# A chunk's 576 down columns split as 512 and 64 instead of 256 and 320

**Profile.** One profiled execution on the slowest core, in us unless ns is written; L12 is line 12 of the kernel. 1 busy time (PEld: TensorE's weight loads), 2 busy tenths in 40 slices (PEclk: granted clock), 3 DMA queues, 4 the chain that ended last, 5 costly groups with the idle time before them and its releaser, 6 DMA issues.

```text
span 925.0 us, 15560 instructions
## 1 busy us (share of the span) xinstructions
PE 892.5 (96%) x4968; PEld 805.5 (87%) x4968; DVE 648.0 (70%) x1195; ACT 370.1 (40%) x691; POOL 446.1 (48%) x423
## 2 busy tenths in 40 slices
PE   8799899999999999999999999499999999999996
PEld 7687788888888888888888888499999999999996
DVE  5767878678678678678678677556666666666664
ACT  5535334334334334334334333433443443443441
POOL 4344345345346345345245244356666666666640
PEclk9899999999999999999999999799999999999998
DMA  8564654554654554654554555677677677677661
GB/s 298 172 202 128 205 160 125 177 153 122 185 155 117 178 155 125 185 157 117 173 167 117 181 161 152 182 189 197 187 198 186 187 195 188 187 195 188 187 171 46
DMA packets 112568, 156.21 MB, mean 169 GB/s; under 512 B 28608, under 2 KB 82496, under 8 KB 112544
## 3 DMA queue, kind: packets, MB, share of 16 engines
q1 hardware_dynamic: 88992, 81.98, 30.1%
q0 software_dynamic: 23552, 73.95, 29.0%
HBM read 124.42 MB, written 31.46 MB: 169 GB/s over the span
## 4 chain that ended last, share of the span: by engine, by line
PE 89%; DMA 3%; DVE 3%; POOL 2%; issue 2%; ACT 1%; SPq 0%; DVEq 0%; ACTq 0%; POOLq 0%
PE ps L1267 30%; PE ps L1144 11%; PE ps L1146 11%; PE ps L1145 11%; PE ps L1174 5%; PE ps L1176 5%; PE ps L1175 5%; PE ps L1205 4%; PE ps L1206 4%; POOL raw L487 2%; DMA s_raw<-in_w_down 1%; DMA raw<-in_b_all,row 1%; PE ps L1290 1%; PE ps L1278 1%; PE ps L1292 1%
## 5 line engine op out<-in xcount | busy, mean ns | idle before, releaser
L487 POOL DMA_INDIRECT raw<-in_b_all,row x96 | 107.1, 1115 | 259.7 <-DVE b_gu L807 245.4
L1144 PE MATMUL ps<-wgu_hi,xt_hi 128*128 128x480 f32 (+2 forms) x544 | 204.1, 375 | 5.4 <-DVE wgu_lo L780 5.4
L1146 PE MATMUL ps<-wgu_hi,xt_lo 128*128 128x480 f32 (+2 forms) x544 | 204.0, 375 | 0.0
L1145 PE MATMUL ps<-wgu_lo,xt_hi 128*128 128x480 f32 (+2 forms) x544 | 203.5, 374 | 0.0
L487 POOL DMA_INDIRECT raw<-in_agu_all,row x128 | 138.4, 1081 | 56.2 <-issue 53.5
L487 POOL DMA_INDIRECT raw<-in_ad_all,row x128 | 132.8, 1038 | 44.4 <-issue 39.8
L807 DVE SCALAR_TENSOR_TENSOR b_gu<-raw,of_lo,b_gu 128x1024 fp32r<-128x1024 f32 (+2 forms) x96 | 109.7, 1170 | 54.4 <-ACT b_gu L557 54.4
L557 ACT ACTIVATE b_gu<-raw 128x1024 fp32r<-128x1024 f32 (+2 forms) x96 | 91.1, 966 | 103.2 <-DMA raw<-in_b_all,row 103.0
L1144 PEld LDWEIGHTS ps<-wgu_hi,xt_hi 128*128 128x128 f32 x544 | 102.5, 188 | 21.2 <-issue 6.2
L1145 PEld LDWEIGHTS ps<-wgu_lo,xt_hi 128*128 128x128 f32 x544 | 102.5, 188 | 15.7
L1146 PEld LDWEIGHTS ps<-wgu_hi,xt_lo 128*128 128x128 f32 x544 | 102.4, 188 | 14.5
(11 more groups left out here) (129 smaller groups left out, 1833.6 us busy)
## 6 DMA issues: line engine op xcount, KB each, us to landing
turned<-blocks SPq DMA_DIRECT2D x64, 256.0 KB
raw<-turned SPq DMA_DIRECT2D x64, 176.0 KB, 4.1
sums<-turned SPq DMA_DIRECT2D x64, 176.0 KB, 4.3
raw<-in_x_cols SPq DMA_DIRECT2D x16, 512.0 KB, 4.9
act_sb<-in_x_rows SPq DMA_DIRECT2D x32, 256.0 KB
out<-act_sb SPq DMA_DIRECT2D x32, 256.0 KB, 2.6
turned<-blocks SPq DMA_DIRECT2D x32, 192.0 KB
sums<-in_w_gu SPq DMA_DIRECT2D x9, 256.0 KB, 4.7
```

What stands on the lines that cost most here:

```text
L487: return nc.gpsimd.indirect_dma_start(to, None, rows, bass.IndirectOffsetOnAxis(at, 0)).then_inc(sem, 16)
L1144: nc.tensor.matmul(ps, x_hi, w_hi, start=(c == 0), stop=False)
L1145: nc.tensor.matmul(ps, x_hi, w_lo, start=False, stop=False)
L1146: last = nc.tensor.matmul(ps, x_lo, w_hi, start=False, stop=(with_a and c == HC - 1))
```

**Starting point.**

| what | before |
|---|---|
| time, median of 3 runs | 927.15 us (926.75 to 929.46) |
| the profiled execution | 927.07 us, its span 925.0 us |
| TensorE matmuls busy | 892.5 us, 96% of the span, 4968 instructions |
| TensorE weight loads | 805.5 us, 4968 instructions |
| VectorE / ScalarE / GpSimd busy | 648.0 / 370.1 / 446.1 us |
| mean granted TensorE clock | 0.984 |
| second pass | from 596.8 us to the end |

**Computes.**

```python
def lora_add(base, inp, A, B):              # A, B picked by lora_indices
    t = jnp.einsum('bri,bni->bnr', A[idx], inp)
    return base + jnp.einsum('bor,bnr->bno', B[idx], t) * 0.5
gate = lora_add(einsum('bnh,fh->bnf', x, W_gate), x, A_gate, B_gate)
up = lora_add(einsum('bnh,fh->bnf', x, W_up), x, A_up, B_up)
act = silu(gate) * up                        # [128, 32, 1376]
x = x + lora_add(einsum('bnf,hf->bnh', act, W_down), act, A_down, B_down)
x = x + einsum('bct,bcd->bdt', x, W_mix[condition])   # 32 x 32 per sample
```

**Change tried.** The three products of a chunk each become one of the 512 down columns into the set's first bank, and one of the 64 adapter columns into its second bank. `adapt_down` adds onto the 512 columns with two products of 512 columns instead of four of 256, and `h_sum` reads one bank instead of the two halves. The weights of both instructions of a pair are the same, as they were.

```diff
         def td_out(tile):
-            return d_banks[1][1][:, HH:HH + SR] if tile.parity else d_banks[0][0][:, 0:SR]
+            return d_banks[tile.parity][1][:, 0:SR]
...
                 dve.wait_ge(x_ld[tile.parity], tile.of_parity(16))
-                rows = xr[tile.parity].rearrange("p (a n) -> p a n", a=2)
-                nc.vector.tensor_tensor(rows, d_both(tile), rows, ALU.add).then_inc(h_done, 1)
+                nc.vector.tensor_tensor(xr[tile.parity], d_banks[tile.parity][0], xr[tile.parity], ALU.add
+                                        ).then_inc(h_done, 1)
...
                     for t, (a, w) in enumerate(((0, 0), (0, 1), (1, 0))):
-                        for half, cols in enumerate(halves(tile)):
-                            last = nc.tensor.matmul(d_banks[tile.parity][half][:, 0:cols.stop - cols.start],
-                                                    at_part(a, tile, b)[0:r, k - batches[b].start, :], wd(w, k)[0:r, cols],
+
+                        for to, cols in ((d_banks[tile.parity][0], slice(SR, SR + H)), (td_out(tile), ad_cols(tile))):
+                            last = nc.tensor.matmul(to, at_part(a, tile, b)[0:r, k - batches[b].start, :], wd(w, k)[0:r, cols],
                                                     start=(k == 0 and t == 0), stop=(k == FC - 1 and t == 2))
...
-                for half in range(2):
-                    cols = b_dn[:, HH * half:HH * (half + 1)]
-                    nc.tensor.matmul(d_out(tile, half), tdt_hi, cols, start=False, stop=False, skip_group_check=True)
-                    last = nc.tensor.matmul(d_out(tile, half), tdt_lo, cols, start=False, stop=True,
-                                            skip_group_check=True)
-                last.then_inc(d_mm, 1)
+                to = d_banks[tile.parity][0]
+                nc.tensor.matmul(to, tdt_hi, b_dn, start=False, stop=False, skip_group_check=True)
+                nc.tensor.matmul(to, tdt_lo, b_dn, start=False, stop=True, skip_group_check=True).then_inc(d_mm, 1)
```

More of the change, by code:

```diff
@@ L70, in build @@
     AD = FC * RANK
-    HH = H // 2
     TURNED = FC * Q
@@ L151, in build @@
         banks = [[two_banks[s][n // 2][:, n % 2, :] for n in range(4)] for s in range(2)]
-        d_two = two_banks[1]
         d_banks = (banks[1][0:2], banks[1][2:4])
```

**Forecast.** The prediction took TensorE to set the second pass's pace: a pair goes from 0.264 us to 0.23 + 0.11 = 0.34 us, 0.08 us more, times 1056 is 84 us, giving 1011 us, range 954 to 1020.

**Outcome.** The kernel now needs 8.9% more time.

The changed kernel takes 1010.61 us (median of 4 runs, 1009.99 to 1011.41), the kernel before 926.95 us beside it: a ratio of 1.0888, 95% interval 1.087 to 1.0905, so 83.7 us more. The profiled execution has a span of 1009.6 us against 925.0 us.

What follows compares the result with a forecast made beforehand.

Steps and rivals of the forecast that it cites:

- the main term: Second pass, TensorE: a 64-column product at about 0.11 us makes each pair 0.08 us longer, times 1056 is 84 us.
- loose bounds: Weight load on TensorE: bounded only from above, at the 0.12 us spacing of 256 columns; warm-up products took 0.21 us each.
- the floor: Second pass, TensorE: least time of a 64-column product, which must hide the next product's weight load, put at about 0.11 us.
- a floor of half the size: Second pass, TensorE: a 64-column product at 0.06 us, about 30 us more, 958 us; no chance of its own given.

**Why the prediction was right.**

The forecast was 1011 us and the measured time is 1010.61 us. Its mechanism held: TensorE alone sets the time, and a product of 64 columns costs far more than its columns. That the number agrees to 0.4 us is partly luck, as the size of the main term was picked between loose bounds.

- **TensorE alone sets the pace of the second pass.** It was busy for all of the 100 us from 700 to 800 us, at full clock, and it still is, with 573 products in place of 740. 82.3 of the 84.6 us between the two spans lie in the second pass.
- **Columns, products and loads stay (nearly) the same in number, so only the split matters.** Two products that share 576 columns cost 0.263 us as 256 + 320 and 0.343 us as 512 + 64, in a row of ten such pairs. The 0.080 us times 3 products, 11 chunks and 32 tiles (1056) are 84 us; 83.7 us were measured. Over whole tiles the difference is 2.54 us, which gives 81 us; the rest of the difference between the two profiled executions is a start of the second pass that is 2.3 us later (596.8 and 599.1 us), and a stretch at the lower granted clock (0.50) at its beginning that is about 4 us longer, worth some 2 us.
- **A 64-column product costs about 0.11 us, not the 0.03 us of its columns.** With 20 of a tile's 33 narrow products left out the kernel took 937.61 us (one run), 73.0 us less, 0.114 us for each of the 640.
- **The main cause of the slower time is the weight load that the narrow product can't cover.** The next wide product needs 128 weight columns, 0.11 us from one load's start to the next; 64 columns of work are 0.03 us, and TensorE stands for the rest with its record showing it busy (the wide product behind a narrow one is recorded with 0.47 us, one behind a wide one with 0.39). With 64 weight columns instead of 128 in 29 of a tile's 33 wide products, which leaves half of their rows uncomputed, the pair fell from 0.343 to 0.290 us and the kernel to 964.0 us. It isn't that such a wide product is shorter in itself: behind another 512-column product it took 0.26 us to the next wide one with either number of weight columns, the narrow product included. The same halving in the narrow products, whose own load lies under a 512-column product, left 1007.4 us (one run).
- **The size of the floor had weak support.** The forecast named the load of the next product's weights as what the narrow product must hide, and put the narrow product at 0.11 us. What it had read bounded the load only from above, at the 0.12 us between two products of 256 columns, and a floor of half the size stood beside it as a case of its own. Its other support was the 28 products of 128 columns before the first pass, 0.21 us each. These are transposes in plain f32, not fp32r products, and the support doesn't hold: with 128 columns in place of 64 in each narrow product the kernel took 1008.93 us, and a pair 0.342 us, so that a product of 128 columns costs 0.11 us here.
- **The sum was rounded up once.** 0.23 + 0.11 is 0.34 us, which is 0.076 us above 0.264 and not 0.08; times 1056 that is 80 us and 1007 us. The pair measured 0.343 us, and the rounding happened to lie on the right side. For half the floor the same terms give 27 us and 955 us, not about 30 and 958.

On the load itself the Trainium skill, "TensorE: Matmul & The Clock Gate", section "LDWEIGHTS (loading the stationary operand)", says that it takes the number of weight columns divided by 1.2 in ns; by that an estimate is 107 ns for 128 and 53 ns for 64. The measurements agree: 0.11 us between two loads of 128, and 0.053 us less in each pair when the load that counts had 64. The same page of the Trainium skill, section "Back-to-back issue gap", says that both operations of a load and matmul pair set the spacing, which is what was seen; its sustained 131 ns for 512 columns was not, since 512-column fp32r products stood 0.23 us apart here.

**What to carry to other kernels.**

In a stream where every product loads its own weights, a product costs the larger of two things: its own columns, and the load of the product after it. At a granted clock of 1.00 (2.4 GHz) the starts here were 0.12 us apart for 256 columns, 0.23 us for 512, and 0.26 us for 256 + 320 together, which is 0.01 to 0.02 us a product plus its columns at 2.4 GHz. But with 128 weight columns to load for the next product it was never under 0.11 us, for 64 columns as for 128; with 64 weight columns to load, 64 columns took 0.06 us. So cut a width that doesn't fit one bank into parts that each cover a load (256 + 320 here), and don't split off a narrow rest. By these numbers a part covers the load from about 240 columns up, an estimate; only 256 was run. If a narrow product is unavoidable, the next one's weight columns are what to reduce, or useful columns can be put into it (128 instead of 64 cost nothing). TensorE's busy share, 97% here, doesn't show such a stand: look at the distance between starts, and at a mean duration that is longer behind a narrow product.

Small differences between runs of such kernels can come from elsewhere. The versions with 64 and with 128 columns in the narrow product differ by 1.7 us in time but not in the tile (12.45 and 12.46 us). To compare them, take a product that each tile has once, and measure from tile to tile.

**What the runs showed of the hardware.**

- Two products in a row with the same weights load them twice: there are 4904 loads for 4904 products. Even a load that brings what is already there costs its time when it isn't covered. The high by high and high by low products of a chunk have the same weights, the high part of the activations, and low by high has others. All pairs start 0.34 or 0.35 us apart (757.37, 757.71, 758.06, 758.40 us in the timeline after), whether the load beside the narrow product brings the same weights again or new ones.
- A load recorded with 188 ns occupies TensorE for only about 0.11 us, and one of 64 columns, recorded with 134 ns, for about 0.055 us: they are 54 ns apart in the record, and 0.053 us apart in what they cost.
- A wide product that waits for its weights is recorded as begun: its start lies 0.02 us behind the start of its own load (757.37 and 757.35 us), and the wait is in its duration.
